# Last layer of a fused four-layer kernel: three batches instead of four, four shared units moved to the end, and one root for two sequences

**Profiler page.** One profiled execution on the slowest core, in us unless ns is written; L12 is line 12 of the kernel. 1 busy time (PEld: TensorE's weight loads), 2 busy tenths in 40 slices (PEclk: granted clock), 3 DMA queues, 4 the chain that ended last, 5 costly groups with the idle time before them and its releaser, 6 DMA issues.

```text
span 1822.3 us, 23730 instructions
## 1 busy us (share of the span) xinstructions
PE 1438.3 (79%) x6020; PEld 861.6 (47%) x6020; DVE 1384.7 (76%) x2716; ACT 975.8 (54%) x1676; POOL 1389.5 (76%) x980
## 2 busy tenths in 40 slices
PE   4777744426899889988899889988985888999980
PEld 3666543312344334433344334433433666997770
DVE  3888831113999999999999999999996477568884
ACT  1555511104665666556665666566642466887760
POOL 2555565754999999999999999999992677647776
PEclk7999955557999999998998999989998899999995
DMA  5433277423312332223322331234212223545552
GB/s 143 121 91 119 82 239 156 62 39 129 129 59 87 123 134 85 73 109 134 111 80 76 134 134 59 86 122 153 71 75 80 86 74 90 152 130 153 158 141 81
DMA packets 201421, 198.61 MB, mean 109 GB/s; under 512 B 22664, under 2 KB 180296, under 8 KB 197064
## 3 DMA queue, kind: packets, MB, share of 16 engines
q1 hardware_dynamic: 178568, 172.09, 28.9%
q0 software_dynamic: 22784, 25.71, 7.1%
HBM read 138.31 MB, written 61.90 MB: 110 GB/s over the span
## 4 chain that ended last, share of the span: by engine, by line
PE 38%; DVE 23%; issue 13%; POOL 6%; DMA 2%; ACT 2%; DVEq 2%; POOLq 0%; SPq 0%; ACTq 0%
PE bank L1287 14%; DVE hst L1647 12%; PE bank L1242 6%; DVE prod L1663 2%; PE bank L1403 2%; PE bank L1380 2%; PE bank L1393 2%; POOL yg L855 2%; PE bank L1404 2%; PE bank L1377 2%; PE bank L1276 2%; PE bank L1300 1%; PE bank L1240 1%; PE bank L1254 1%; DVE st L1458 1%
## 5 line engine op out<-in xcount | busy, mean ns | idle before, releaser
L794 POOL TENSOR_TENSOR dbx<-u,ball 128x1024 f32<-128x1024 f32 x256 | 613.4, 2492 | 5.2 <-POOL u L825 2.8
L1647 DVE TENSOR_TENSOR_SCAN hst<-bank,dbx 128x512 f32<-128x512 f32 x512 | 592.0, 1205 | 9.4 <-ACT bank L998 5.2
L1287 PE MATMUL bank<-prod,ident 128*128 128x512 f32 x1024 | 518.2, 644 | 19.0 <-DVE prod L1663 15.1
L998 ACT ACTIVATE bank<-dt,aneg 128x511 f32<-128x511 f32 x512 | 346.3, 687 | 274.9 <-DVE hst L1647 273.2
L1287 PEld LDWEIGHTS bank<-prod,ident 128*128 128x128 f32 x1024 | 209.3, 207 | 262.3 <-issue 213.4
L1663 DVE TENSOR_TENSOR prod<-hst,bank 128x1024 f32<-128x1024 f32 x192 | 233.4, 1216 | 17.2 <-DVE hst L1647 13.8
L803 POOL TENSOR_TENSOR prod<-hst,call 128x1024 f32<-128x1024 f32 x64 | 160.6, 2509 | 27.4 <-DVE hst L1647 27.3
L855 POOL DMA_INDIRECT yg<-expert_rows,row_of x128 | 127.3, 995 | 59.3 <-issue 36.3
L1271 PE MATMUL bank<-parts,sel_c 128*128 128x512 bf16 x192 | 76.7, 401 | 73.7 <-DVE prod L1663 73.0
L1242 PE MATMUL bank<-x2T,inc 128*128 128x512 f32 x256 | 116.1, 596 | 0.0
L843 POOL DMA_INDIRECT sorted_rows<-x3b,row_of x80 | 78.4, 981 | 30.1 <-issue 25.5
(11 more groups left out here) (287 smaller groups left out, 2870.3 us busy)
## 6 DMA issues: line engine op xcount, KB each, us to landing
ball<-b_rows SPq DMA_DIRECT2D x32, 2048.0 KB, 7.0
call<-b_rows SPq DMA_DIRECT2D x16, 1024.0 KB, 9.4
xr<-sorted_rows SPq DMA_DIRECT2D x48, 256.0 KB, 4.0
expert_rows<-yu SPq DMA_DIRECT2D x48, 256.0 KB
xg_rows<-xg SPq DMA_DIRECT2D x16, 320.0 KB, 2.5
xt<-in_x SPq DMA_DIRECT2D x16, 256.0 KB, 3.0
xT<-in_xT SPq DMA_DIRECT2D x16, 256.0 KB, 3.2
resid_rows<-zero SPq DMA_DIRECT2D x16, 256.0 KB, 3.3
```

Of the source, the lines that this page charges most:

```text
L794: gp.tensor_tensor(dbx[n % NDB][:, :, :], u[s.par][:, :, :], ball[:, n:n + 1, :].to_broadcast([P, NH, SEQ]), ALU.mult).then_inc(dbx_rdy, 1)
L998: act.activation(da_ps[h][:, 1:SEQ], dt_[s.par][:, h, 1:SEQ], ACT.Exp, scale=aneg[:, h, n:n + 1]).then_inc(da_rdy, 1)
L1287: last = mm(y_ps[:, h, :], ident[:, :], from_[:, h, :], start=False, stop=(n == NS - 1), skip_group_check=True)
L1647: dve.tensor_tensor_scan(h_of[:, h, :], da_ps[h][:, :], dbx[n % NDB][:, h, :], 0.0, ALU.mult, ALU.add).then_inc(scan_rdy, 1)
```

**Timings so far.**

- median of three runs: 1816.99 us (1816.09 to 1823.87)
- the profiled execution's own time: 1824.31 us
- its span in the profile: 1822.3 us
- PE busy: 1438.3 us (79%)
- DVE busy: 1384.7 us (76%)
- ACT busy: 975.8 us (54%)
- POOL busy: 1389.5 us (76%)

**Reference program.**

```python
def _L1_ffn_ref(x, ...):                     # x: 8192 tokens x 128
    scores = softmax(x @ gate_w.T)           # 8 experts
    _, idx = top_k(scores + gate_b, 2)       # two of them for each token
    w = take_along_axis(scores, idx)
    h = silu((x @ w1[e] + b1[e]) * (x @ w3[e] + b3[e]))   # hidden width 176
    y = sum over the two e of w_e * (h @ w2[e] + b2[e])
    z = shared expert, same form, of every token
    return y + z
x = layernorm(x + L1_ssm(x))
x = layernorm(x + L1_ffn(x))
```

**Patch.** The batches become 6, 6 and 4 sequences, which makes 16 + 16 + 12 = 44 routed units. The units' order becomes the shared units of sequences 0, 1 and 6 to 15, then all routed units, then the shared units of sequences 2 to 5; those four add to a sum that was combined before, and their statistics follow them. The choice of experts for the first batch moves into the last step of the state-space layer on VectorE, with the softmax's exponential on ScalarE, two memsets each on GpSimd, and the count on PE ahead of the first unit's products; the reload of ten sequences moves ahead of the last store of that layer. Placing the rows is one step instead of two for the later batches. GpSimd's root takes two sequences at a time, and four for sequences 2 to 5: seven roots instead of sixteen. Results are normalised from the accumulator, in a new order. Everything that was indexed by "g < 16" now asks whether g is a routed unit.

```diff
-BATCH = (6, 5, 3, 2)
+BATCH = (6, 6, 4)
...
 N_UNIT = sum(units_of)
 batch_of_seq = [b for b, n in enumerate(BATCH) for _ in range(n)]
 batch_of_unit = [b for b, n in enumerate(units_of) for _ in range(n)]
-S_ORDER = (0, 6, 7, 8, 9, 10, 11, 12, 1, 13, 2, 14, 3, 15, 4, 5)
+LATE = (2, 3, 4, 5)
+S_ORDER = (0, 1) + tuple(range(6, NB)) + LATE
+N_FIRST = NB - len(LATE)
+N_ALL = NB + N_UNIT
 KEPT = BATCH[0]
-AFTER = 3
 last_pos = [S_ORDER.index(q) for q in last_seq]
-COMBINE_AT = [37, 39, 41, 44, 46, 48, 51, 53, 55, 58, 60, 62, 65, 80, 80, 80]
+LAST = N_ALL + 3
+COMBINE_AT = [35, 37, 39, 41, 44, 46, 48, 50, 52, 54, 57, 59, 61, LAST, LAST, LAST]
+ROOTS = ((0, 2), (6, 2), (8, 2), (10, 2), (2, 4), (12, 2), (14, 2))
+ROOT_AFTER = {3: 0, 9: 1, 11: 2, 13: 3, 14: 4}
+ROOT_OF = {q + i: r for r, (q, n) in enumerate(ROOTS) for i in range(n)}
+OUT_ORDER = [q + i for q, n in ROOTS for i in range(n)]
+FINISH_AT = {0: 42, 1: 43, 6: 55, 7: 56, 8: 59, 9: 60}
+STATS_ORDER = sorted(range(NB), key=lambda q: (N_FIRST + N_UNIT + 2 + LATE.index(q), 0) if q in LATE else (COMBINE_AT[q], 1 + q))
...
+def is_routed(g):
+
+    return N_FIRST <= g < N_FIRST + N_UNIT
+
+
+def seq_of(g):
+
+    return S_ORDER[g if g < N_FIRST else g - N_UNIT]
...
+                if m and not s:
+                    sp.wait_ge(op_mm, NB)
+                    for done in st_x3:
+                        sp.wait_ge(done, 16 * (NB // 2 - 1))
+                    for q in range(KEPT, NB - 2):
+                        load_x3(q)
                 if m:
                     store_x3(m)
...
+                    if m and not s and n == 0:
+                        gp.wait_ge(scan_rdy, NB * NS * NH)
+                        for k in range(2):
+                            gp.memset(hgb[k][0:64, :], 0.0)
+                            gp.memset(hgb[k][ONE, :], 1.0).then_inc(m_init, 1)
+                            gp.wait_ge(m_init, 2 + k)
...
-            def root(q):
-                rsqrt(rs3[q % 2], mv3[q % 2], Seq(0, q), o_mv, o_rs)
+            def root(at):
+                q, n = ROOTS[at]
+                r = rs3[:, q * TT:(q + n) * TT]
+                gp.wait_ge(o_mv, 8 * (max(STATS_ORDER.index(q + i) for i in range(n)) + 1))
+                gp.tensor_scalar(r, mv3[:, q * TT:(q + n) * TT, 1], LN_EPS, None, ALU.add).then_inc(o_rs, 1)
+                gp.wait_ge(o_rs, 2 * at + 1)
+                gp.tensor_tensor(r, r, neghalf[:, 0:n * TT], ALU.pow).then_inc(o_rs, 1)
 
             gp.wait_ge(ld_x3[0], X3_LOADS[0])
             for b in range(len(BATCH)):
                 send_rows(b)
             for q in range(NB):
                 fetch_rows(q)
-                if q:
-                    root(q - 1)
-            root(NB - 1)
+                if q in ROOT_AFTER:
+                    root(ROOT_AFTER[q])
+            root(len(ROOTS) - 2)
+            root(len(ROOTS) - 1)
...
+                    if m and not s and n == 0:
+                        soften(0)
                     if m and not s and n == 5:
                         rows_up(0)
-                        soften(0)
...
                     if g + 1 < hi:
                         rows_up(g + 1)
+                    if g == 0:
+                        count(0)
                     if lo <= g < hi:
                         hidden(g)
-                        if g == 0:
-                            count(0)
...
+            def iteration(f, s, m, ahead):
+                for n in range(NS):
...
+                    if m and not s and n == 0:
+                        dve.wait_ge(pprod_rdy, NP * NB)
+                        scores(0)
+                    if m and n == 0:
+                        gated(m)
+                    if m and not s and n == 1:
+                        choose(0)
+                        choose_second(0)
+                    if m and n == 3:
...
+            def add_shared(g):
+                q = seq_of(g)
+                dve.wait_ge(yu_mm, g + 1)
+                if q in LATE:
+                    dve.wait_ge(of_rdy, 2 * TT * (q + 1))
+                    tt(acc[:, of_seq(q), :], blk4(yu_ps), acc[:, of_seq(q), :], ALU.add).then_inc(yu_rdy, 1)
+                    dve.wait_ge(yu_rdy, g + 1)
+                    statistics(q)
+                else:
+                    tt(acc[:, of_seq(q), :], blk4(yu_ps), x3_of(q), ALU.add).then_inc(yu_rdy, 1)
+
+            def statistics(q):
+                stats_of(acc[:, of_seq(q), :], st3, mv3[:, of_seq(q), :], Seq(0, STATS_ORDER.index(q)), o_mv)
...
             def combine(q):
                 dve.wait_ge(yg_got[q % 3], (q // 3 + 1) * 2 * TT * 16)
-                dve.wait_ge(yu_rdy, NB)
+                dve.wait_ge(yu_rdy, N_FIRST)
                 dve.wait_ge(route1, batch_of_seq[q] * ROUTE + ROUTE)
                 for k in range(TT):
                     j = q * TT + k
-                    stt(acc[:, j, :], yg[q % 3][:, k, 0, :], gate[:, 0, j:j + 1], acc[:, j, :], ALU.mult, ALU.add).then_inc(of_rdy, 1)
+                    base = x3_tile(j) if q in LATE else acc[:, j, :]
+                    stt(acc[:, j, :], yg[q % 3][:, k, 0, :], gate[:, 0, j:j + 1], base, ALU.mult, ALU.add).then_inc(of_rdy, 1)
                 for k in range(TT):
                     j = q * TT + k
                     dve.wait_ge(of_rdy, 2 * q * TT + k + 1)
-                    need(dve, ofin_rdy, j - 2 * TT + 1)
-                    stt(of[q % 2][:, k, :], yg[q % 3][:, k, 1, :], gate[:, 1, j:j + 1], acc[:, j, :], ALU.mult, ALU.add).then_inc(of_rdy, 1)
-                dve.wait_ge(of_rdy, 2 * (q + 1) * TT)
-                need(dve, o_rs, 2 * (q - 1))
-                stats_of(of[q % 2], st3, mv3[q % 2], Seq(0, q), o_mv)
+                    stt(acc[:, j, :], yg[q % 3][:, k, 1, :], gate[:, 1, j:j + 1], acc[:, j, :], ALU.mult, ALU.add).then_inc(of_rdy, 1)
+                if q not in LATE:
+                    dve.wait_ge(of_rdy, 2 * (q + 1) * TT)
+                    statistics(q)
 
             def finish(q):
-                need(dve, st_o[q % 2], ST_ALL + q // 2 * 16)
-                normalise(ofin[q % 2], of[q % 2], mv3[q % 2], rs3[q % 2], Seq(0, q), o_rs, ofin_rdy)
+                f, at = OUT_ORDER.index(q), ROOT_OF[q]
+                need(dve, st_o[f % 2], ST_ALL + f // 2 * 16)
+                normalise(ofin[f % 2], acc[:, of_seq(q), :], mv3[:, of_seq(q), :], rs3[:, of_seq(q)], Seq(0, at), o_rs, ofin_rdy)
...
             def units(lo, hi):
                 for g in range(lo - 1, hi + 3):
-                    if lo == 0 and 0 <= g - 2 < NB:
+                    if 0 <= g - 2 < hi and not is_routed(g - 2):
                         add_shared(g - 2)
                     if lo <= g < hi:
                         gated_a(g)
                         gated_b(g)
-                        if 0 <= g + 2 - NB < N_UNIT:
-                            take_weights(g + 2 - NB)
-                        if g - 4 in last_pos[1:]:
-                            place_rows_end(last_pos.index(g - 4))
+                        if 0 <= g + 2 - N_FIRST < N_UNIT:
+                            take_weights(g + 2 - N_FIRST)
                         if g - 3 in last_pos[1:]:
                             place_rows(last_pos.index(g - 3))
+                            place_rows_end(last_pos.index(g - 3))
...
-                    if lo == NB:
-                        for q in range(NB):
-                            if COMBINE_AT[q] + AFTER == g:
-                                finish(q)
-                            if COMBINE_AT[q] == g:
-                                combine(q)
-
-            scores(0)
-            choose(0)
-            choose_second(0)
-            for k in range(2):
-                dve.memset(hgb[k][0:64, :], 0.0)
-                dve.memset(hgb[k][ONE, :], 1.0).then_inc(m_init, 1)
+                    for q in range(NB):
+                        if COMBINE_AT[q] == g:
+                            combine(q)
+                    for q in OUT_ORDER:
+                        if FINISH_AT.get(q, LAST) == g:
+                            finish(q)
+
             place_rows(0)
             place_rows_end(0)
-            units(0, NB)
-            units(NB, NB + N_UNIT)
-            LAST = NB + N_UNIT + 2
-            for q in range(NB):
-                if COMBINE_AT[q] > LAST:
-                    combine(q)
-                if q and COMBINE_AT[q - 1] + AFTER > LAST:
-                    finish(q - 1)
-            finish(NB - 1)
+            units(0, N_ALL)
+            combine(13)
+            finish(10)
+            finish(11)
+            combine(14)
+            for q in LATE:
+                finish(q)
```

More of the change, by code:

```diff
@@ L314, in build @@
         yg = [sb(f"yg{k}", [P, TT, 2, D]) for k in range(3)]
-        of = [sb(f"of{k}", [P, TT, D]) for k in range(2)]
         ofin = [sb(f"ofin{p}", [P, TT, D]) for p in range(2)]
         st3 = sb("st3", [P, TT, 6])
-        mv3 = [sb(f"mv3_{p}", [P, TT, 2]) for p in range(2)]
-        rs3 = [sb(f"rs3_{p}", [P, TT]) for p in range(2)]
```

(114 more changed lines are left out.)

46 lines of the change are left out of this document (22 added, 24 removed).

**Predicted.** GpSimd was taken to set the end: fetches and roots give 1766 us at the least, batch 2's results give 1775; with a 15 us tail the end is near 1790, or 1785 us by the metric, range 1769 to 1803.

**Effect.** Change in run time: -2.3%.

| | before | after |
|---|---|---|
| median | 1817.65 us (4 runs, 1816.09 to 1823.87) | 1775.64 us (4 runs, 1774.37 to 1779.44) |
| ratio | | 0.9767 (95% interval 0.9747 to 0.9788) |
| span in the profile | 1822.3 us | 1777.8 us |

The kernel is 42.0 us faster by the medians. The profiled executions differ by 44.5 us; of these 2.5 us are there already when the last scan of the state-space layer starts, ahead of nearly all that the change touches. It is at 1383.8 us before and at 1381.3 us after. What is left from T to the end is 438.5 us before and 396.5 us after: 42.0 us again, all in the last layer.

What follows compares the result with a forecast made beforehand.

Steps and rivals of the forecast that it cites:

- Four shared units behind the routed ones take 23 us off the front: Front of the last layer's unit chain: four shared units leave it, so routed results begin 23 us earlier.
- The early choice brings 12 us, of which 10 count: Start of the last layer: batch 0's rows placed about 12 us earlier, counted as 10 because choosing delays the last statistics.
- The first routed result at 1502, batch 0 ready at 1577, the sends done by 1571: Last layer: routed results begin near 1502, batch 0 is ready at 1577, sends begun near 1407 finish by 1571, just in time.
- The last batch's result, 32 fetches and two large roots bind the end: End bound: batch 2's last result at 1723, store 3 us, 32 fetches 41 us, two large roots 8 us, giving 1775.
- four routed units are worth their own 20 us: Unit chain of the last layer: four routed units vanish, saving 20 us.
- Seven roots cost 25 us: GpSimd after batch 0 is ready: seven roots take about 25 us beside 164 us of fetches, giving 1766 at the least.
- A tail of 15 us instead of 9: Behind the last fetch: four finishes queue on two buffers, so the tail takes 15 us instead of 9.

**Why the kernel got faster, and where the forecast was off.**

The main cause: the last layer's chain of units gives its routed results some 41 us earlier (the first 110.3 us behind the last scan of the state-space layer, where it was 151.1), and so GpSimd, which fetches at a steady 1.25 us a block of rows, comes to its last fetch 44.7 us earlier (381.9 us behind the scan, where it was 426.6). What it does with the 41 us stands in its own trace. Its first fetch starts 30.3 us earlier (195.7 us behind the scan, where it was 226.0), as there it is now held by its own sends and not by the units. From the first to the last fetch it takes 186.2 us where it took 200.6: it no longer stops 15.6 us for statistics and has seven roots instead of sixteen, and it stops 11.8 us for the results of the second batch (batch 1), for which it did not wait before. Behind the last fetch the kernel after takes 2.7 us more (14.6 us, where it was 11.9).

Two parts of the change bring the units forward, and each of them is worth about 20 us. With the four late shared units put back ahead of the routed ones the kernel took 1797.8 us, 0.9876 of the kernel before instead of 0.9767, and its end came 22.0 us later in the trace. With the front put back (the first batch's choice of experts, the reload of ten sequences from HBM, and the sequence that is the second unit) it took 1798.9 us, 0.9874 of the kernel before, and its end came 20.4 us later. The two sum to 42.4 us, and the change measured 42.0. That is no proof that the rest of the change is worth nothing: put back alone, the sixteen single roots cost 7.6 us in the trace and the four batches 6.1, and all four parts sum to 56.1 us. So the costs overlap, and a kernel with two of these parts undone at once was not run.

The forecast said 1785 us with a range of 1769 to 1803; measured were 1775.6. The way was right, and the gain was 42 us where 32 were forecast. Step by step:

- **Four shared units behind the routed ones take 23 us off the front.** Right: put back ahead of them, these units moved the first routed result by 23.6 us and the end by 22.0.
- **The early choice brings 12 us, of which 10 count.** This is the term that was mis-sized. The first shared result came 45.5 us behind the last scan before and 26.5 after, so the front gave 19 us; undone as a whole it cost 20.4. The forecast looked at VectorE's choice and the count alone, but the old chain was held by PE, which sat 15.4 us waiting for the rows of the second unit (sequence 6) from HBM and 5.9 us more for VectorE, which placed the rows in between. After, the second unit is a sequence whose rows stayed in SBUF, and neither wait is there. With the choice alone put back the first send moved by 4.5 us and the end by 6.6; with the reload alone put back the end moved by 5.9. The rest of the 20.4 us goes with the second place or with the three steps together, which no run separates. The row of the 15.4 us was in the trace of the kernel before, with the transfer's name beside it.
- **The clock.** Before, PE was granted 0.59 of its full clock over those 15 us, in which it was idle, and 0.66 over the next 21.6 us, so mostly the lower of its two levels (1.2 of 2.4 GHz) while the first unit ran; after, it was 0.60 over 11 us in which PE waited 2.9 us for VectorE, and 0.94 over the next 11. In the kernel before the two matmuls of one product took 1.92 us at 1408.3 us, where 0.50 was granted, and those of another of the same form 1.02 us at 1411.7, where 0.99 was. The forecast left this out; it is part of the 19 us and was not measured by itself.
- **The first routed result at 1502, batch 0 ready at 1577, the sends done by 1571.** The first came at 1491.6 us, which is the missing 10 us of the front. The fetches did start at 1577.0, but not for the reason given: they followed the last send of 1575.7 at once, and the sixteenth unit's result, the last of batch 0, had left PSUM at 1569.6 already. So this number is luck. The sends began at 1400.6 us, 6 us earlier than forecast, and ended some 5 us later; between them GpSimd stopped 11.8 us, 5.8 of them for batch 1's placed rows and 6.0 for earlier sends.
- **The last batch's result, 32 fetches and two large roots bind the end.** Wrong. GpSimd waited 11.8 us for batch 1, whose fetches start at 1653.0 us, and never for batch 2, whose last result left PSUM at 1710.8 us, while batch 1 was being fetched. Behind that wait came 80 fetches and four roots without another of more than a third of a microsecond. The forecast never asked for batch 1, though its own figures have the gap: its 32nd unit at 1502 + 31 x 5.15 + 3 = 1665 us, the 48 fetches of batch 0 over at 1577 + 48 x 1.28 = 1638. That four routed units are worth their own 20 us was part of this step. With the batches of 6, 5, 3 and 2 put back and 48 units the last fetch even started 6.5 us earlier, and only a tail of 27.2 us instead of 14.6 behind it made that kernel end 6.1 us later behind the last scan.
- **Seven roots cost 25 us.** Too much, and no row stood behind it: the seven powers are 13.5 us and the additions ahead of them 1.9, where sixteen took 18.5 and 4.1. More is gone from the waits: before, GpSimd stopped 15.6 us for statistics among its fetches, after 0.3. With sixteen single roots put back the kernel's trace was 7.6 us longer, but one of them stood where it waited 11.9 us for statistics, so that is no pure count of roots.
- **A tail of 15 us instead of 9.** From the last fetch's landing it is 12.0 us (1765.8 to 1777.8) against 9.4 (1812.9 to 1822.3). The way was right; the forecast was 3 us too long.

So the forecast had the late shared units right, in mechanism and in size, half of the front's size, and the wrong last link. That its end of 1790 us in the trace was only 12 us off the measured 1777.8 is partly luck, as its bound (1775 for the last landing) and the true one (1765.8) happen to lie close.

The Trainium skill, in "Perfetto Trace Analysis", section "Optimization Strategy", says that a kernel may have regimes with different most-contended engines, and that within one the gaps on that engine are to be followed to what ends them. The traces agree: over the whole span of the kernel after PE (80%), GpSimd (78%) and VectorE (77%) can hardly be told apart, while GpSimd's longest gap among its fetches, 21.7 us before and 11.8 us after, ends with a routed unit's store in both and so names the units' chain.

The Trainium skill, in "DMA: Bandwidth & Descriptors", section "Anatomy of one DMA — SWDGE (gpsimd) path", fits such a DMA's time as 2.0 us plus its bytes over 436 GB/s; for a fetch of 64 KB that is an estimate of 2.15 us. The traces show 2.53 us from the last fetch's start to its landing, in both kernels, and the measured time is the one to use here.

**What to carry to other kernels.**

When one engine serves batches one after the other at a fixed pace, look for the last time that it waits: the end is that point plus all its work behind it, and only what brings that point forward, or thins the work behind it, counts. Work that no later stage waits for (here the shared expert of four sequences) belongs behind the work that is waited for, as long as its own tail still hides. Ahead of a serial stage, read which transfer each engine's long idle time names: moving a computation earlier gives little while the first unit still waits for a reload, and the first units should be those whose data is still on the chip.

**What the runs showed of the hardware.**

GpSimd's power has a large part that grows with its elements. In the kernel before 128x4 values took 1.04 us (median), in the kernel after 128x8 took 1.67 us at the least and 128x16 2.93 us: about 0.16 us for each value of a partition and 0.4 us fixed (an estimate, worked out from the three). So merging saves little of the arithmetic: the sixteen single powers of the kernel before took 18.5 us in all, and the seven merged ones 13.5. The row after, with both forms (shortest, median and longest in ns):

```profile
L896 POOL TENSOR_TENSOR rs<-rs,neghalf x7: 1667/1678/2935, 1618.8 to 1769.8; 128x8 f32<-128x8 f32 x6, 128x16 f32<-128x16 f32 x1
```

The start of the last scan, which stands ahead of the work that these kernels change, was between 1376.9 and 1384.0 us in the eight profiled executions, a spread as large as some of the parts are worth. Reading each trace from that scan takes this spread out. What varies behind it from one execution to the next was not measured, as each kernel has one trace.
